# Halved rows, a bias row in the weights, and scatters that add into two DRAM sums

**Profiler page.** The page is one execution under the profiler, slowest core; times in us unless marked ns, Lnnn a source line. Parts: engine busy times, 40 slices in busy tenths (PEclk is TensorE's granted clock), DMA queues, the critical chain, the costliest instruction groups (busy, mean ns, idle before and its releaser), DMA issues.

```text
span 830.7 us, 15347 instructions
## 1 busy us (share of the span) xinstructions
PE 675.2 (81%) x3546; PEld 423.0 (51%) x3546; DVE 668.5 (80%) x1933; ACT 421.6 (51%) x933; POOL 512.8 (62%) x884
## 2 busy tenths in 40 slices
PE   5989998998967120499999999999999999956663
PEld 2455655566546110266666666666666666522331
DVE  4736786886876789399999999999999999928885
ACT  2437576776644556255555555555555555512222
POOL 0000046665474667288888888888888888865440
PEclk9979999999985655699999999999999999965655
DMA  8930012222121555233444343434343444278712
GB/s 307 364 162 1 0 58 86 86 74 82 71 94 62 187 181 177 92 99 99 109 108 109 101 109 104 109 109 109 101 114 99 111 108 109 81 299 352 243 36 101
DMA packets 52523, 103.89 MB, mean 125 GB/s; under 512 B 8608, under 2 KB 37424, under 8 KB 50656
## 3 DMA queue, kind: packets, MB, share of 16 engines
q1 hardware_dynamic: 35168, 61.05, 25.0%
q0 software_dynamic: 13056, 37.77, 12.1%
q10 hardware_dynamic: 4224, 4.19, 1.5%
HBM read 58.53 MB, written 44.45 MB: 124 GB/s over the span
## 4 chain that ended last, share of the span: by engine, by line
POOL 42%; issue 18%; PE 16%; DVE 13%; DMA 4%; ACT 4%; POOLq 2%; SPq 1%; DVEq 1%; ACTq 0%
POOL expert_out L904 18%; POOL routed L889 8%; POOL arena L912 6%; PE PS L465 5%; POOL arena L917 5%; PE PS L496 2%; POOL arena L913 2%; DVE small L1003 2%; PE PS L654 2%; POOL arena L915 2%; PE PS L488 2%; PE PS L473 1%; PE PS L648 1%; DMA routed<-arena,small 1%; PE PS L513 1%
## 5 line engine op out<-in xcount | busy, mean ns | idle before, releaser
L889 POOL DMA_INDIRECT routed<-arena,small x128 | 142.5, 1113 | 194.5 <-DVE small L1131 152.8
L667 ACT ACTIVATE arena<-PS 128x256 f16<-128x256 f32 (+2 forms) x172 | 71.3, 420 | 240.2 <-PE PS L585 173.6
L904 POOL DMA_INDIRECT expert_out<-arena x144 | 154.4, 1072 | 42.7 <-issue 30.3
L465 PE MATMUL PS<-arena 128*128 128x512 f32 x256 | 122.8, 621 | 7.4 <-ACT arena L667 7.4
L597 PE MATMUL PS<-W,arena 128*128 x288 | 109.7, 381 | 0.0
L598 PE MATMUL PS<-W,arena 128*128 x288 | 109.7, 381 | 0.0
L599 PE MATMUL PS<-W,arena 128*128 x288 | 109.6, 380 | 0.0
L585 PE MATMUL PS<-K,arena 128*128 128x128 f32 x288 | 55.9, 276 | 37.7 <-DMA arena<-routed 35.1
L1280 DVE TENSOR_SCALAR arena<-PS,small 128x256 f32<-128x256 f32 x144 | 69.7, 484 | 17.0 <-PE PS L599 5.8
L617 PE MATMUL PS<-W,arena 128*128 x288 | 78.6, 273 | 0.6 <-issue 0.3
L465 PEld LDWEIGHTS PS<-arena 128*128 128x128 f32 x256 | 48.3, 199 | 60.4 <-issue 49.6
(11 more groups left out here) (160 smaller groups left out, 1407.5 us busy)
## 6 DMA issues: line engine op xcount, KB each, us to landing
arena<-routed SPq DMA_DIRECT2D x144, 144.0 KB
W<-expert_out SPq DMA_DIRECT2D x32, 512.0 KB, 7.2
W<-w_gu SPq DMA_DIRECT2D x8, 1024.0 KB, 13.5
X<-x SPq DMA_DIRECT2D x8, 512.0 KB, 5.4
W<-w_dn SPq DMA_DIRECT2D x4, 1024.0 KB, 7.5
out<-X ACTq DMA_DIRECT2D x8, 512.0 KB, 2.9
routed<-K SPq DMA_DIRECT2D x17, 144.0 KB
expert_out<-arena POOLq DMA_INDIRECT x144
```

The lines of the kernel that those rows point to most:

```text
L465: last = mm(PS[:, 2 + c % 2, :], WcT[:, k, c * P:(c + 1) * P], xT[:, k, :], start=(k == 0), stop=(k == KT - 1))
L667: return nc.scalar.activation(o, i, ACT.Copy, **kw)
L889: pool.indirect_dma_start(routed, bass.IndirectOffsetOnAxis(ap=idx, axis=0), rows[b][:, jk // TOPK, :], None).then_inc(rows_sent[b], 16)
L904: pool.indirect_dma_start(expert_out, bass.IndirectOffsetOnAxis(ap=dst[u], axis=0), yb[u], None).then_inc(y_sent[u], 16)
```

**Timings so far.**

- median time: 834.7 us
- profiled execution: 832.53 us, span 830.7 us
- first stage and turn to the experts: about 0 to 350 us
- expert stage: about 350 to 728 us
- end stage: about 728 to 830.7 us
- busy shares: PE 81%, DVE 80%, POOL 62%, ACT 51%
- bytes: 58.53 MB read, 44.45 MB written

**Computes.**

```python
x = x + layernorm(attn(layernorm(x)))       # 16 x 256 tokens of 256 numbers
# attn: gates = (x @ W_in.T) @ W_gate.T + b_gate; c = f*c + i*cd along the sequence; h = o*tanh(rms(c)); h @ W_out.T
x = x + layernorm(moe(layernorm(x)))
# moe: top_val, top_idx = top_k(x @ router.T + router_bias, 4); weights = softmax(top_val)
gate_up = einsum('th,ehd->etd', x, gate_up_proj) + gate_up_proj_bias
gate = minimum(gate_up[..., ::2], 7); up = clip(gate_up[..., 1::2], -7, 7)
out = einsum('etd,edh->eth', (up + 1) * gate * sigmoid(1.702 * gate), down_proj) + down_proj_bias
out = (out * weights).sum(over experts)
```

**Change tried.**

- The normalised row is split into its two f16 halves in the first stage, before the scatter, so that the tile load brings halves and four f16 transposes and one copy prepare them.
- The gate and up bias no longer has a product of its own: the last input row of the weights carries it, after that row has been subtracted from the others by 16 GpSimd transfers that add; the last element of the token's row is set to 1. The router is treated likewise.
- A row's destination and weight come by a small transfer per tile of their own instead of GpSimd's copies.
- The expert scatter adds into one of two zeroed DRAM sums with one row per token; a tile waits until the tile two before it, which went to the same sum, has landed.
- The row scatters of the first stage go in two lanes, each of which waits for its last transfer, but for the last two blocks.
- The gate's limit is applied after the activation; the lags of the stages of a tile grow by one.
- The end stage loads two rows per token, adds them on VectorE and runs with three accumulators.

```diff
-UN = 6
+UN = 8
+MU = 16
+NB = 3
+NX = 3
...
+            for a in range(SUMS):
+                sp.dma_start(sums[a][0:TOKENS, :].rearrange("(n p) d -> p n d", p=P),
+                             zero.unsqueeze(1).to_broadcast([P, NTILE, DIM])).then_inc(zero_sent, 16)
...
+            sp.wait_ge(minus_done, 16 * E)
+            sp.wait_ge(bias_out, 16)
+            sp.dma_start(W[P - 1:P, AHEAD * PART:(AHEAD + PARTS_GU) * PART]
+                         .rearrange("o (e k x) -> o e k x", e=E, k=KT)[:, :, KT - 1, :],
+                         bias_mem.rearrange("(o e) x -> o e x", o=1)).then_inc(bias_in, 16)
...
+            def row_transposes(j):
+                pe.wait_ge(x_in[j % UN], 16 * (j // UN + 1))
+                if j >= 1:
+                    pe.wait_ge(xq_ready, j)
+                for k in range(2 * KT):
+                    last = nc.tensor.transpose(xT16[:, k * P:(k + 1) * P], xrow[j % UN][:, k * P:(k + 1) * P], ident16[:, :])
+                last.then_inc(x_mm, 1)
...
-                mm(acc, KB[:, ds(e * P + B_PICK, P)], bias_gu[:, :], start=True, stop=False)
-                pe.wait_ge(xh_ready, j + 1)
-                pe.wait_ge(xl_ready, j + 1)
+                acc = PS[:, j % 3, :]
+                pe.wait_ge(xq_ready, j + 1)
                 w = W16[:, ds(e * (2 * PART), 2 * PART)]
                 for k in range(KT):
                     hi, lo = [w[:, h * PART + k * 2 * FF:h * PART + (k + 1) * 2 * FF] for h in range(2)]
-                    mm(acc, xh[j % 2][:, k, :], hi, start=False, stop=False)
-                    mm(acc, xh[j % 2][:, k, :], lo, start=False, stop=False)
-                    last = mm(acc, xl[j % 2][:, k, :], hi, start=False, stop=(k == KT - 1))
+                    mm(acc, xq[j % NX][:, k, :], hi, start=(k == 0), stop=False)
+                    mm(acc, xq[j % NX][:, k, :], lo, start=False, stop=False)
+                    last = mm(acc, xq[j % NX][:, KT + k, :], hi, start=False, stop=(k == KT - 1))
...
+            def add_sums(g):
+                pe.wait_ge(zz_ready, g + 1)
                 for h in range(2):
-                    for u in range(2):
-                        mm(PS[:, 2 + 2 * b + h, u * DIM:(u + 1) * DIM], sT[b][:, (2 * h + u) * P:(2 * h + u + 1) * P],
-                           Bdn[:, :], start=(u == 0), stop=False)
-                if more:
-                    transpose_weights(g + 1, 1 - b)
-                for h in range(2):
-                    pe.wait_ge(zz_ready, 2 * g + (h + 1))
-                    mm(PS[:, 2 + 2 * b + h, :], ident, zz[h], start=False, stop=True).then_inc(zz_free, 1)
-
-            transpose_weights(0, 0)
-            with pe.Fori(0, NBLK // 2 - 1) as i:
-                for b in range(2):
-                    combine(2 * i + b, b)
-            combine(NBLK - 2, 0)
-            combine(NBLK - 1, 1, False)
+                    last = mm(PS[:, 2 + 2 * (g % 3) + h, :], identY, zz[g % 2][:, 2 * h:2 * h + 2, :].rearrange("p u d -> p (u d)"),
+                              start=False, stop=True)
+                last.then_inc(z_mm, 1)
...
+            def row_high(t, par):
+                act.wait_ge(x2_ready, t + 1)
+                act.wait_ge(rows_free, t + 1)
+                copy(rows16[par][:, :, 0:DIM], x2, scale=float(2 ** X_BITS)).then_inc(hi_ready, 1)
...
+            def evac_row(j):
+                act.wait_ge(x_mm, j + 1)
+                if j >= NX:
+                    act.wait_ge(gu_mm, j + 1 - NX)
+                copy(xq[j % NX].rearrange("p k t -> p (k t)"), xT16).then_inc(xq_ready, 1)
...
+                    evac_row(j + 1)
+                if 0 <= j - A_LAG < TILES:
+                    t = j - A_LAG
+                    act.wait_ge(aT_mm, t + 1)
+                    copy(ah[t % 2], PS[:, 4 + t % 2, 0:FF].rearrange("p (k t) -> p k t", k=KT),
                          scale=act_scale).then_inc(ah_ready, 1)
-                if j >= 3:
-                    u = (j - 3) % UN
-                    act.wait_ge(dst_ready, j - 2)
-                    if j - 3 >= UN:
-                        act.wait_ge(y_sent[u], 16 * ((j - 3) // UN))
-                    act.wait_ge(y2_mm, j - 2)
-                    copy(yb[u], PS[:, 6 + (j + 1) % 2, 0:DIM], scale=wgt[u]).then_inc(y2_ready, 1)
+                if j >= D_LAG:
+                    t = j - D_LAG
+                    u = t % UN
+                    act.wait_ge(meta_in[t % MU], 16 * (t // MU + 1))
+                    if t >= UN:
+                        act.wait_ge(y_sent[u], 16 * (t // UN))
+                    act.wait_ge(y2_mm, t + 1)
+                    copy(yb[u], PS[:, 6 + t % 2, 0:DIM], scale=wgt[t % MU]).then_inc(y2_ready, 1)
+                if j < TILES:
+                    act.wait_ge(gu_mm, j + 1)
+                    nc.scalar.activation(sg[j % NB], PS[:, j % 3, 0:FF], ACT.Tanh, scale=tanh_scale).then_inc(sg_ready, 1)
+            evac_row(0)
...
+            def norm_z(g):
+                act.wait_ge(rz_ready, g + 1)
+                if g >= 2:
+                    act.wait_ge(yo_ready, g - 1)
+                for u in range(BT):
+                    last = nc.scalar.activation(
+                        yz[g % 2][:, u, :], PS[:, 2 + 2 * (g % 3) + u // 2, (u % 2) * DIM:(u % 2 + 1) * DIM],
+                        ACT.Identity, bias=mr2[:, u:u + 1], scale=r2[:, u:u + 1])
+                last.then_inc(yz_ready, 1)
...
+            def scatter(t):
+
+                b = t % 2
+                per = BT * TOPK // 2
+                pool.wait_ge(slot_ready, t + 1)
+                pool.wait_ge(lo_ready, t + 1)
                 for jk in range(BT * TOPK):
+                    lane = jk % 2
+                    if (t or jk >= 2) and t < NBLK - 2:
+                        pool.wait_ge(rows_sent[lane], 16 * (per * t + jk // 2))
                     idx = slot[b][:, jk:jk + 1].bitcast(u32)
                     pool.indirect_dma_start(routed, bass.IndirectOffsetOnAxis(ap=idx, axis=0),
-                                            rows[b][:, jk // TOPK, :], None).then_inc(rows_sent[b], 16)
-                pool.wait_ge(rows_sent[b], 16 * BT * TOPK * i + 16 * BT * TOPK)
+                                            rows[b][:, jk // TOPK, :], None).then_inc(rows_sent[lane], 16)
+                for lane in range(2):
+                    pool.wait_ge(rows_sent[lane], 16 * per * (t + 1))
                 pool.sem_inc(rows_free, 1)
...
+            pool.wait_ge(nrow_out, 16)
+            pool.wait_ge(s_moe, 16 * (1 + PARTS_GU // 2))
+            for e in range(E):
+                pool.dma_start(W[:, (e + AHEAD) * PART:(e + AHEAD + 1) * PART].rearrange("p (k x) -> p k x", k=KT),
+                               neg_mem[e:e + 1, :].unsqueeze(1).to_broadcast([P, KT, 2 * FF]),
+                               accum_op=ALU.add).then_inc(minus_done, 16)
+
+            for t in range(NBLK):
+                scatter(t)
+
+            for j in range(TILES):
+                u = j % UN
+                pool.wait_ge(meta_in[j % MU], 16 * (j // MU + 1))
+                if j == 0:
+                    pool.wait_ge(zero_sent, 16 * SUMS)
+                pool.wait_ge(y2_ready, j + 3)
+                if j >= SUMS:
+                    pool.wait_ge(y_sent[(j - SUMS) % UN], 16 * ((j - SUMS) // UN + 1))
+                pool.indirect_dma_start(sums[j % SUMS], bass.IndirectOffsetOnAxis(ap=dst[j % MU], axis=0),
+                                        yb[u], None, compute_op=ALU.add).then_inc(y_sent[u], 16)
...
+            def row_low(t, par):
+                dve.wait_ge(hi_ready, t + 1)
+                v.scalar_tensor_tensor(rows16[par][:, :, DIM:2 * DIM], x2, float(2 ** X_BITS),
+                                       rows16[par][:, :, 0:DIM], ALU.mult, ALU.subtract).then_inc(lo_ready, 1)
...
-                    v.tensor_scalar(gate[b], PS[:, 2 + b, 0:FF], gu_inv, LIMIT, ALU.mult, ALU.min).then_inc(gate_ready, 1)
-                    L.send(v.tensor_scalar(up[b], PS[:, 2 + b, FF:2 * FF], gu_hi, gu_lo, ALU.min, ALU.max))
-                if j + 2 < TILES:
-                    x_low(j + 2)
-                if j < TILES:
+                    b = j % NB
+                    acc = PS[:, j % 3, :]
                     dve.wait_ge(sg_ready, j + 1)
-                    L(v.scalar_tensor_tensor(glu[b], sg[b], 1.0, gate[b], ALU.add, ALU.mult))
-                    v.scalar_tensor_tensor(act_[b], up[b], gu_one, glu[b], ALU.add, ALU.mult).then_inc(act_ready, 1)
-                if 0 <= j - 1 < TILES:
-                    a_low(j - 1)
+                    L.send(v.tensor_scalar(up[j % 2], acc[:, FF:2 * FF], gu_hi, gu_lo, ALU.min, ALU.max))
+                    L(v.scalar_tensor_tensor(glu[j % 2], sg[b], 1.0, acc[:, 0:FF], ALU.add, ALU.mult))
+                    v.scalar_tensor_tensor(act_[b], glu[j % 2], glu_hi, up[j % 2], ALU.min, ALU.mult).then_inc(act_ready, 1)
...
+            def sum_two(g):
+                for a in range(SUMS):
+                    dve.wait_ge(z_in[SUMS * g + a], 16)
```

(188 more changed lines are left out.)

283 lines of the change are left out of this document (137 added, 146 removed).

**Estimate beforehand.** The prediction took the matmul engine PE to bound the expert stage, if the adding scatter keeps up. From 834.7 us it took 26 (expert stage), added 12 (first stage) and took 12 (end stage): 808.7, stated as 808, range 782 to 855.

**Outcome.** Change in run time: +8.0%.

The changed kernel takes 902.9 us (median of 9 runs, 899.93 to 907.29) against 835.8 us before (10 runs): ratio 1.0803, 95% interval 1.0778 to 1.0827. Its profiled execution spans 903.4 us where that of before spans 830.7.

What follows compares the result with a forecast made beforehand.

Steps and rivals of the forecast that it cites:

- A bias product less saves about 0.18 us per tile, 26 us over 144 tiles: Expert stage: dropping one 512-column bias product per tile saves PE an estimated 0.18 us of 2.60, 26 us over 144 tiles.
- Four f16 transposes for two f32 ones: Expert stage, per tile on PE: four f16 transposes of half the width replacing two f32 ones should change little.
- The adding scatter keeps up if it lands in some 3.3 us: Expert stage: landing in some 3.3 us, two sums in turn give about 2.2 us per tile, under PE's 2.42.
- The rival that was named as strongest: Expert stage: adding scatter lands in 4.7 us, sets about 2.9 us per tile, kernel about 880 us; slower had chance 0.30.
- The first stage gets two passes per block, adding weight transfers and paced scatters: 12 us more: First stage: a ScalarE and a VectorE pass per block, adding weight transfers and paced row scatters add 12 us.
- The row scatters were already on the chain of waits: First stage: row scatters, now mostly only two in flight, were already on the chain of waits; within the 12 us added.
- The end stage loses 12 us: End stage, 102 us: half the bytes read and no GpSimd pair sums, VectorE's chain stays; 12 us less.

**Why the prediction was wrong.**

It forecast 808 us, with a range of 782 to 855, faster than the 834.7 before; the kernel takes 902.9, 8% slower.

The main cause: new work was put into the engines' orders at places where other engines wait for what stands behind it. Three such places cost about 100 us. With those three alone mended (one pass earlier, one wait aimed at the transfer that matters, one copy earlier) and all other parts of the change kept, the kernel took 797.0 us, 106 less, on a chip where the kernel before took 839.3.

The steps of the forecast, each in brief, and what came of it:

- *A bias product less saves about 0.18 us per tile, 26 us over 144 tiles.* This held, and was a little low. Tiles follow each other every 2.39 us for 2.60, which is 30 us over 144 tiles; 11 of them are lost again behind PE's last product (next step), and the expert stage is 22 us shorter. Four f16 transposes for two f32 ones changed little, as was said.
- *The adding scatter keeps up if it lands in some 3.3 us.* It lands 3.8 us after its issue begins, and 0.7 us pass from there to the next issue on the same sum, which makes 4.5 to 4.6 us for two tiles, about 2.3 per tile, just under PE's 2.39. The forecast had 2.2 by other terms: it added 1.07 us of issue to a landing that is counted from the issue's start, and left the 0.7 us out. So that the sum came near was partly luck. The scatter ends some tiles behind PE: 15 us pass between PE's last product and the last landing, where 4 did before. That the small margin is the reason was not tested. The rival that was named as strongest, 4.7 us to land and 2.9 us per tile, did not come.
- *The first stage gets two passes per block, adding weight transfers and paced scatters: 12 us more.* This step failed; it is 77 us more. They were put in as a lump of 12 us, and of the passes and the transfers it was not asked who waits for them. The 1.04 us pass on ScalarE that makes the high f16 half of a block's rows stands behind four squares of weights and gate work, 13 us after its input is there; VectorE's pass for the low half waits 5.1 us for it, the statistics of the next block wait behind the low half, and the block goes from 28.8 to 36.3 us. With that pass moved right behind the normalisation, and nothing else, the kernel took 871.5 us. In the first block the same pass waits 27 us for a bias row that lands at 122.8 us, after 16 adding weight transfers, though its buffer is free when a much earlier transfer is out; with the wait put on that one alone the kernel took 876.8 us.
- *The row scatters were already on the chain of waits*, which was to make the pacing cost. While the blocks run it did not: with the pacing left out the kernel took 900.7 us (one run) and a block still 36.9 us. GpSimd idles 11 to 15 us per block until VectorE's slots.
- *The end stage loses 12 us.* This step failed in its sign: it is 17 us longer. VectorE's chain was seen as what bounds it. In fact ScalarE's copy of the next weights came behind the normalisation, which comes behind VectorE's Newton steps; PE's bias products waited for the copy, and the products that bring in the sums stood behind them. So nothing overlapped, 14.6 us per group of 512 tokens for 10.45 before. With the copy put ahead of the normalisation alone the kernel took 859.3 us and a group 6.8 us.

The Trainium skill, "PSUM — Partial Sum Buffer", section "Engine vs sequencer instructions", says "ScalarE/VectorE/GpSimdE queues are strict FIFO". The trace agrees: ScalarE sat 26.99 us before the first block's high half, waiting for the bias row, and the gate chunk behind it in its order then ran at once, without a wait of its own.

With the three orders mended, first stage, expert stage and end stage come out at +14.6, -21.2 and -28.4 us, where +12, -26 and -12 were forecast: the three waits are what the forecast left out. That +14.6 is near +12 is in part luck, since some 9 us of it come with a wait of ScalarE's squares for the same bias row, in the one block that takes 36.8 us where most take 27.7.

**What to carry to other kernels.**

A pass put into an in-order engine costs what stands behind it on every engine that waits: before pricing it by its length, follow the loop from block to block, ask which engine takes its result first, and what that engine would do next if it weren't waiting. When a pass is added, issue it where its input is ready, and let it wait on the transfer that frees its buffer and not on a later one that happens to imply it. In a rolling pipeline, work for group g+2 belongs ahead of the step of group g that waits for a slow chain, else the lead is lost.

**What was unexpected of the hardware.**

A scatter that adds takes 1.54 us of GpSimd's issue where the plain one took 1.07, and mostly lands 3.7 to 3.9 us after its issue begins where the last plain one took 2.39: adding into DRAM costs some 1.4 us per transfer of 128 rows of 1 KB, on a transfer with at most one other in flight. The Trainium skill, "DMA: Bandwidth & Descriptors", section "Rules for kernel authors", says that an accumulating transfer reads its destination and writes it later, with nothing that holds the bytes between, so that the earlier transfer's semaphore has to be waited for; this kernel does so for each sum, and no run here left that wait out.

A wait on PE is paid again in clock. Busy time by stretch of the changed kernel (PE, PEld, DVE, ACT, POOL, granted clock, DMA share, GB/s):

```profile
197.80:204.20 6.40, 0.00 (x0) 0.00 (x0) 5.23 (x22) 2.42 (x6) 4.82 (x5) 0.89 0.24 92
204.25:210.60 6.35, 6.35 (x11) 2.77 (x11) 4.85 (x15) 2.76 (x4) 4.10 (x3) 0.58 0.28 93
```

After 6.4 us with no product the granted clock is 0.58, near the lower level of 1.2 GHz (full speed is 2.4), and the eight gate products take 6.3 us; in the kernel before the same eight took 3.7 us with 1.00 granted, behind an idle stretch of 1.25 us. In the five blocks of 36.3 us these products take 5.6 to 6.6 us, so by estimate 2 to 2.9 of the 7.5 us that a block lost are the clock's. With the high-half pass moved up, PE idles 1.5 us at that place, the clock stays at 1.00 and the eight take 3.7 us again. In the end stage the granted clock is 0.60 with the loop (800 to 830 us of the span) and 0.78 in the same stretch once the copy is moved, and a group's eight bias products go from 3.77 to 1.99 us.
